# Opening of a megakernel: the first batch's head stage reordered among the weight preparation, and a value bias folded into the output bias

**Trace summary.** One profiled execution on the slowest core, in us unless ns is written; L12 is line 12 of the kernel. 1 busy time (PEld: TensorE's weight loads), 2 busy tenths in 40 slices (PEclk: granted clock), 3 DMA queues, 4 the chain that ended last, 5 costly groups with the idle time before them and its releaser, 6 DMA issues.

```text
span 1387.9 us, 19128 instructions
## 1 busy us (share of the span) xinstructions
PE 1107.7 (80%) x6612; PEld 793.2 (57%) x6612; DVE 878.0 (63%) x2237; ACT 597.4 (43%) x1274; POOL 465.3 (34%) x363
## 2 busy tenths in 40 slices
PE   3647798889887798877778798897878888887867
PEld 2534344444453443566566586685676676675756
DVE  3445776786777668538647658668637648558543
ACT  2211355445546346742632633634633623634611
POOL 2130230131131311304624526517405517517412
PEclk8856798898988789988999999999988999999978
DMA  3013113122213220021000000100110100100000
GB/s 117 1 42 57 25 44 57 24 73 47 36 43 90 37 54 32 1 77 38 31 1 17 31 17 1 77 32 20 47 54 1 47 16 0 45 15 30 0 30 16
DMA packets 25038, 49.27 MB, mean 36 GB/s; under 512 B 5248, under 2 KB 16128, under 8 KB 24960
## 3 DMA queue, kind: packets, MB, share of 16 engines
q1 hardware_dynamic: 18048, 39.88, 11.1%
q10 hardware_dynamic: 6912, 8.39, 1.8%
HBM read 27.02 MB, written 8.39 MB: 26 GB/s over the span
## 4 chain that ended last, share of the span: by engine, by line
PE 53%; DVE 22%; ACT 9%; issue 7%; POOL 4%; SPq 2%; DMA 1%; ACTq 0%; DVEq 0%; POOLq 0%
PE bank L1472 11%; PE bank L1473 9%; PE bank L1474 9%; PE bank L1690 4%; PE bank L1486 4%; PE bank L1583 4%; PE bank L1614 4%; DVE nmax L1213 3%; PE bank L1680 3%; PE bank L1672 2%; ACT prob L989 2%; DVE sumsq L1274 2%; DVE xn L1082 2%; POOL rnorm L792 1%; DVE rotated L1290 1%
## 5 line engine op out<-in xcount | busy, mean ns | idle before, releaser
L1213 DVE TENSOR_REDUCE nmax<-bank 128x1 f32<-128x512 f32 x256 | 168.1, 682 | 46.0 <-PE bank L1583 45.4
L937 ACT ACTIVATE p<-bank 128x512 f32<-128x512 f32 x256 | 146.2, 595 | 110.6 <-PE bank L1603 109.2
L792 POOL TENSOR_TENSOR rnorm<-sumsq_f,half_neg 128x16 f32<-128x16 f32 x32 | 92.9, 2904 | 276.1 <-DVE sumsq_f L1285 276.1
L810 POOL TENSOR_TENSOR prob<-prob,erec 128x512 f32<-128x512 f32 (+1 forms) x128 | 121.9, 954 | 158.1 <-DVE erec L1333 156.0
L1583 PE MATMUL bank<-kstack,qstack 48*128 48x512 f32 x256 | 124.9, 534 | 61.3 <-DVE nmax L1213 44.9
L1583 PEld LDWEIGHTS bank<-kstack,qstack 48*128 48x128 f32 x256 | 48.4, 204 | 149.7 <-DVE nmax L1213 96.9
L1603 PE MATMUL bank<-qstack,kstack 50*128 50x512 f32 x256 | 125.5, 528 | 0.5 <-ACT p L937 0.5
L1472 PE MATMUL bank<-wqkv_hi,hT_hi 128*128 128x512 f32 x192 | 87.4, 455 | 42.9 <-DVE hT_lo L1068 21.5
L1472 PE MATMUL bank<-fT_hi,w_hi 128*128 128x512 f32 x192 | 86.5, 450 | 11.9 <-DVE gelu L1427 10.4
L1680 PE MATMUL bank<-identx,prob 128*128 128x128 f32 x448 | 65.3, 285 | 32.7 <-ACT probT L1909 18.8
L729 POOL TENSOR_TENSOR vareps<-meanvar,ln_eps 128x4 f32<-128x4 f32 x16 | 3.2, 202 | 259.6 <-DVE meanvar L1077 259.5
(11 more groups left out here) (253 smaller groups left out, 2930.1 us busy)
## 6 DMA issues: line engine op xcount, KB each, us to landing
kstack<-kpT_hi SPq DMA_DIRECT2D x64, 64.0 KB, 2.3
qstack<-qpT_hi SPq DMA_DIRECT2D x64, 64.0 KB, 2.3
y_in<-stream SPq DMA_DIRECT2D x8, 512.0 KB, 4.7
r<-stream SPq DMA_DIRECT2D x8, 512.0 KB, 3.3
wqkv_raw<-in_wqkv SPq DMA_DIRECT2D x2, 1536.0 KB, 6.8
w_raw<-in_w SPq DMA_DIRECT2D x2, 1536.0 KB, 6.2
xb<-in_x ACTq DMA_DIRECT2D x4, 512.0 KB, 3.9
cb<-in_ctx ACTq DMA_DIRECT2D x4, 512.0 KB, 5.0
```

The source lines that it names most:

```text
L792: pool.tensor_tensor(rnorm[:], sumsq_f[:], half_neg[:], ALU.pow).then_inc(rnorm_done.sem, 1)
L810: pool.tensor_tensor(prob[:, c, :, lo:], prob[:, c, :, lo:], erec[:, n, :].unsqueeze(2).to_broadcast([P, 2, 2 * P - lo]), ALU.mult).then_i ...
L937: act.activation(p1[:, n % XRING, (k % XG) * SEQ:(k % XG + 1) * SEQ], bank[:, 5 + k % 2, :], ACT.Exp).then_inc(p1_done.sem, 1)
L1213: dve.tensor_reduce(nmax1[:, qt, col:col + 1], bank[:, 3 + i % 2, :], X_AXIS, ALU.max, negate=True).then_inc(nmax1_done.sem, 1)
```

**Old kernel.**

| what | us |
|---|---|
| time, median of 3 runs (1387.51 to 1397.28) | 1397.01 |
| the profiled execution's own time | 1389.73 |
| its span | 1387.9 |
| busy in the span: PE, DVE, ACT, POOL | 1107.7, 878.0, 597.4, 465.3 |
| first 26 us: PE, DVE busy; DMA share | 4.41, 9.48; 0.49 |
| 26 to 126 us: PE, DVE, POOL busy; granted clock | 58.56, 49.45, 21.81; 0.70 |
| 126 to 270 us: PE, DVE, POOL busy; granted clock | 122.34, 102.43, 24.34; 0.84 |

**Computes.**

```python
t  = tanh(g)
xn = layernorm(x)                                   # head stage "s"
s  = (xn @ Wq) @ (ctx @ Wk).T / sqrt(256)           # kernel: xn @ (Wq @ Wk.T) @ ctx.T
x1 = x + t_xattn[0] * (softmax(causal(s)) @ (ctx @ Wv))
x2 = x1 + t_ffn[0] * (mx_quantise(layernorm(x1)) @ mx_quantise(Wff).T + bff)
q  = layernorm(x2) @ w_q.T + b_q                    # stage "p"
k  = ctx @ w_k.T + b_k
v  = ctx @ w_v.T + b_v
x3 = x2 + t_xattn[1] * (softmax_16_heads(q, k) @ v @ out_w.T + out_b)   # stage "x"
```

**Modification.** The head of batch 0 gets a list of its own, `opening()`. In it the preparation of the weights is cut into steps (`w`) that stand between the head's steps, and each consumer waits for its own piece alone. The first three weights are loaded first, under a semaphore of their own; the rope tables go to the end of the load list. The value bias is no longer added to v: it is multiplied by the output weight once (`w_bv`, `w_fold`) and added, with the gate, to the output bias (`w_bias`). GpSimd's two additions (`x1b` in `s_ln`, `x2b` in `x_res`) now wait for the normalisation of the same tile on VectorE, and the slot of `x_res` moves from 45 to 50, behind that of the normalisation (49).

```diff
+def opening():
+
+
+    w = lambda *names: [("w", name, 0) for name in names]
+    s = lambda *names: [("s", name[:-1], 0, int(name[-1])) for name in names]
+    steps = [*s("ln0", "ct0", "ct1"), *w("wa", "wv", "ones"), *s("norm0", "xt0", "xt1"), *w("win"), *s("v0"), *w("q0"), *s("v1"), *w("q1"), *s("qa0", "qa1"),
+             *w("gate", "bv"), *s("s0", "pt0", "s1"), *w("fold"), *s("o0"), *w("q2"), *s("pt1", "s2", "o1"), *w("q3", "q4"), *s("pt2", "s3", "o2"), *w("bias"),
+             *s("pt3", "o3", "ln1")]
+    rest = chain(0)
+    steps += rest[rest.index(("s", "ln", 0, 1)) + 1:]
+    steps.insert(steps.index(("s", "grid", 0, 3)) + 1, ("w", "wout", 0))
+    steps.insert(steps.index(("s", "scale", 0)) + 1, ("w", "ff", 0))
+    return steps
+
+
 def sequence_a():
 
 
-    steps = [("s", "ln", 0, 0), *chain(0)]
+    steps = opening()
...
+
+                def load_piece(at, name, loaded):
                     sp.dma_start(piece(at, KD * DIM).rearrange("p (k n) -> p k n", k=KD),
-                                 io[name].rearrange("(k p) n -> p k n", p=P)).then_inc(const_loaded.sem, 16)
+                                 io[name].rearrange("(k p) n -> p k n", p=P)).then_inc(loaded.sem, 16)
+                load_piece(WQT, "wqT", first_loaded)
+                load_piece(WKT, "wkT", first_loaded)
+                load_piece(piece_at["wv"], "wv", first_loaded)
+                sp.dma_start(gates[:], io["gates"]).then_inc(const_loaded.sem, 16)
+                load_piece(WFF, "wff", const_loaded)
                 sp.dma_start(piece(piece_at["win"], KD * 3 * DIM).rearrange("p (k n) -> p k n", k=KD),
                              io["winT"].rearrange("(k p) n -> p k n", p=P)).then_inc(const_loaded.sem, 16)
                 sp.dma_start(bqk[:], io["bqk"]).then_inc(const_loaded.sem, 16)
-                sp.dma_start(bv[:], io["bv"]).then_inc(const_loaded.sem, 16)
+                for j in range(2):
+                    sp.dma_start(mixed[:, 0, :].rearrange("p (k j r) -> p k j r", k=4, j=2)[:, :, j, :],
+                                 io["bv"][:, j * P:(j + 1) * P].rearrange("p (k r) -> p k r", k=4)).then_inc(const_loaded.sem, 16)
                 sp.dma_start(fbias[:], io["fbias"]).then_inc(const_loaded.sem, 16)
                 sp.dma_start(obias[:], io["obias"]).then_inc(const_loaded.sem, 16)
...
+                sp.dma_start(rope_c0[:], io["rope_c"]).then_inc(param_loaded.sem, 16)
+                sp.dma_start(rope_s0[:], io["rope_s"]).then_inc(param_loaded.sem, 16)
+                sp.wait_ge(const_set.sem, 12)
...
                     reciprocal_root(s_vareps, s_rstd, it, n + 1, meanvar[:, :, 1], vareps[:], rstd[:])
                     if n == 1:
 
+                        pool.wait_ge(s_xn.sem, s_xn.at(it, 2))
+                        if it == 0:
+                            pool.wait_ge(seed_q.sem, 10)
                         pool.tensor_tensor(x1b[:], x1[:], fbias[:].unsqueeze(1).to_broadcast([P, TT, DIM]),
                                            ALU.add).then_inc(x1b_done.sem, 1)
 
@@ -764,17 +789,13 @@
                     reciprocal_root(p_vareps, p_rstd, it, 1, meanvar1[:, :, 1], vareps1[:], rstd1[:])
 
                 def x_res(it):
-                    pool.wait_ge(x2_done.sem, x2_done.at(it, 2))
+                    if it == 0:
+                        pool.wait_ge(seed_q.sem, 12)
+                    pool.wait_ge(p_xn_done.sem, p_xn_done.at(it, 1))
                     if it >= 2:
                         pool.wait_ge(stream_stored.sem, stream_stored.at(it - 1, 0))
                     pool.tensor_tensor(x2b[it % 2][:], x2[:], obias[:].unsqueeze(1).to_broadcast([P, TT, DIM]),
                                        ALU.add).then_inc(x2b_done.sem, 1)
-
-                def p_vp(it, tp):
-                    pool.wait_ge(v1_copied.sem, v1_copied.at(it, tp + 1))
-                    for t in range(2 * tp, 2 * tp + 2):
-                        last = pool.tensor_tensor(v1[:, it % 2, t, :, 0:XD], v1[:, it % 2, t, :, 0:XD], bv[:].rearrange("p (h d) -> p h d", d=XD), ALU.add)
-                    last.then_inc(v1_done.sem, 1)
 
                 def x_proj(it, n, parts, m):
...
-                pool.wait_ge(const_loaded.sem, 16 * 20)
-                pool.wait_ge(seed_q.sem, 11)
...
-                for name, parts, cols in PIECES:
+                def w_piece(name):
+                    n, parts, cols = PIECES[name]
                     act.activation(flat(parts[0]), stage_a[:, piece_at[name]:piece_at[name] + cols], ACT.Copy).then_inc(seed_hi.sem, 1)
-                for j in range(KD):
-                    act.wait_ge(wff_ready.sem, j + 1)
-                    act.activation(wff[0][:, j, :], bank[:, 2 + j, 0:DIM], ACT.Copy).then_inc(seed_hi.sem, 1)
+
+                def w_win(it):
+                    act.wait_ge(const_loaded.sem, 16 * 16)
+                    w_piece("win")
+
+                def w_wa(it):
+                    for m in range(KD):
+                        act.wait_ge(wa_ready.sem, m + 1)
+                        act.activation(stage_a[:, piece_at["wa"] + m * DIM:piece_at["wa"] + (m + 1) * DIM], bank[:, 5 + m, 0:DIM],
+                                       ACT.Copy, scale=DIM ** -0.5).then_inc(wa_scaled.sem, 1)
+                    act.wait_ge(wa_scaled.sem, KD)
+                    w_piece("wa")
+
+                def w_wv(it):
+                    act.wait_ge(first_loaded.sem, 48)
+                    w_piece("wv")
+
+                def w_gate(it):
+                    act.wait_ge(const_loaded.sem, 16 * 16)
+                    act.activation(tgate[:], gates[:], ACT.Tanh).then_inc(tgate_done.sem, 1)
+                    act.activation(bq4[:], bqk[:, 0, :], ACT.Copy, scale=XD ** -0.5).then_inc(tgate_done.sem, 1)
+
+                def w_bv(it):
+                    act.wait_ge(bv_fold.sem, 1)
+                    act.activation(mixed[:, 1, :], bank[:, 7, 0:DIM], ACT.Copy).then_inc(bv_fold.sem, 1)
+
+                def w_ff(it):
+                    for j in range(KD):
+                        act.wait_ge(wff_ready.sem, j + 1)
+                        act.activation(wff[0][:, j, :], bank[:, 2 + j, 0:DIM], ACT.Copy).then_inc(seed_hi.sem, 1)
 
...
+                sc = flat(x3)[:, 0:KD * DIM]
+                grid = step[:, 0:KD * DIM]
+
+                def w_scales(it):
+                    dve.wait_ge(const_loaded.sem, 16 * 16)
+                    block_scales(0, seed_q, wblk, am, qs, qr)
+
+                def w_scaled(it):
+                    dve.wait_ge(seed_q.sem, 3)
+                    dve.tensor_tensor(sc.rearrange("p (a n) -> p a n", n=BLK), wblk, qr.unsqueeze(2).to_broadcast([P, nb, BLK]),
+                                      ALU.mult).then_inc(seed_q.sem, 1)
+                    dve.wait_ge(seed_q.sem, 4)
+                    to_grid(4, 0, seed_q, sc, grid, 0)
+
+                def w_grid(it):
+                    to_grid(4, 0, seed_q, sc, grid, 1)
+                    to_grid(4, 0, seed_q, sc, grid, 2)
+
+                def w_round(it):
+                    to_grid(4, 0, seed_q, sc, grid, 3)
+
+                def w_dequant(it):
+                    dve.wait_ge(seed_q.sem, 8)
+                    dve.tensor_tensor(wblk, sc.rearrange("p (a n) -> p a n", n=BLK), qs.unsqueeze(2).to_broadcast([P, nb, BLK]),
+                                      ALU.mult).then_inc(seed_q.sem, 1)
+
+                def w_bias(it):
+                    dve.tensor_scalar(fbias[:], fbias[:], tgate[:, 1:2], None, ALU.mult).then_inc(seed_q.sem, 1)
+                    dve.tensor_scalar(obias[:], obias[:], tgate[:, 2:3], None, ALU.mult).then_inc(seed_q.sem, 1)
+                    dve.wait_ge(seed_q.sem, 11)
+                    dve.wait_ge(bv_fold.sem, 3)
+                    dve.scalar_tensor_tensor(out=obias[:], in0=bank[:, 4, 0:DIM], scalar=tgate[:, 2:3], in1=obias[:], op0=ALU.mult, op1=ALU.add).then_inc(seed_q.sem, 1)
+
+                def w_piece(name):
+                    n, parts, cols = PIECES[name]
+                    dve.wait_ge(seed_hi.sem, n)
                     dve.tensor_tensor(flat(parts[1]), stage_a[:, piece_at[name]:piece_at[name] + cols], flat(parts[0]).bitcast(F32),
                                       ALU.subtract).then_inc(seed_lo.sem, 1)
-                for j in range(KD):
-                    dve.wait_ge(seed_hi.sem, len(PIECES) + j + 1)
-                    dve.tensor_tensor(wff[1][:, j, :], bank[:, 2 + j, 0:DIM], wff[0][:, j, :].bitcast(F32), ALU.subtract).then_inc(seed_lo.sem, 1)
+
+                def w_ff(it):
+                    for j in range(KD):
+                        dve.wait_ge(seed_hi.sem, 4 + j)
+                        dve.tensor_tensor(wff[1][:, j, :], bank[:, 2 + j, 0:DIM], wff[0][:, j, :].bitcast(F32), ALU.subtract).then_inc(seed_lo.sem, 1)
+
+                def w_gate(it):
+                    dve.wait_ge(tgate_done.sem, 1)
...
-                pe.wait_ge(const_loaded.sem, 16 * 20)
-                for m in range(KD):
+
+                def w_wa(it):
```

(112 more changed lines are left out.)

8 lines of the change are left out of this document (removed).

**Predicted.** Where the change acts, one serial chain, not an engine, was taken to bound the kernel. The terms summed as 1397 - 10 - 8 - 2 = 1377, stated as 1376 us, range 1363 to 1389.

**After the run.** Faster: a run takes 1.4% less time than it did.

The changed kernel takes 1376.31 us (median; 1372.22 to 1380.20) against 1397.14 before: a ratio of 0.9864, 95% interval 0.9814 to 0.9913 (the quotient of the two medians is 0.985). Four executions stand behind each median.

A forecast was written before the change was run, and what follows sets the result against it.

The forecast's parts named there:

- The opening: Batch 0's head: transposes start near 8 us, first scores near 29 to 30 instead of 41.77; 12 us less 2, net 10.
- Nothing later absorbs it: After batch 0's head: the net 10 us lasts to the end, as batch 0's scores hang on this chain.
- GpSimd's two additions behind the normalise: Normalises no longer beside GpSimd's additions: 2 us, twice in batch 0, once in each of batches 1 to 3; 8 of 10 counted.
- The value bias off GpSimd: The bias additions taken from GpSimd bring perhaps 2 us.
- The strongest way to slower: Split ahead of the head on VectorE awaits a late weight, GpSimd's later additions delay every batch's scores: near 1412 us; slower 0.04.

**Why the prediction was right in its time and not in its parts.**

The main cause of the gain is the opening: batch 0's head starts before the weights are prepared, and the preparation fills gaps in it. With TensorE waiting for the last weight again, all preparation put back ahead of the head, and the rest of the change kept, the kernel took 1394.5 us, against 1376.3 with the change and 1395.3 without it. The first 16-head score, the point to which batch 0's head leads, stands at 93.86 us with the change and at 111.30 without it; it stood at 108.18 in that run. The order of its preparation was not quite the one before the change and brought the first transposes 2.4 us later than there, so up to that much of its loss is not the opening's.

The forecast was 1376 us, from three terms that add up to 1377, and 1376.3 was measured. That the total fits so closely is luck. By the medians the terms were off in both directions, and the granted clock had no place in the forecast: it averaged 0.882 with the change and 0.884 without, but with one part of the change alone, the waits of the additions, it fell to 0.8735, and that kernel was 7 us slower.

- **The opening, 12 us earlier at the first scores of the head, less 2 us given back, net 10.** The direction and the mechanism held. Undoing the opening cost 18.2 us as above, or 16.8 by the ratios to the kernel before (0.9984, and 0.9864 with the change): more than 10, also without the 2.4. The scores started at 28.07 us instead of 41.77 (13.7 earlier), and the normalise of x1 behind the attention was 14.0 earlier, so nothing was given back in these two executions. But the time between these two points was 18.8 to 21.6 us in the kernels without preparation steps there and 19.7 to 21.3 in those with them, so a loss of 1 or 2 us is not excluded.
- **"Nothing later absorbs it."** This step failed as a rule, and in the traces it was the clock and not a wait that took the lead. With the opening alone (GpSimd's two additions not waiting, and its additions to v back), the first 16-head score came 15.3 us earlier and the whole was only 5 us shorter (1390.8; ratio 0.9974, 0.9937 to 1.0011). Behind the first score TensorE was idle for 216 us in all, against 218 before: no wait took the lead back. It was busy 19 us longer for the same matmuls, at granted clocks of 0.84, 0.83 and 0.92 in the three stretches that follow instead of 0.86, 0.88 and 0.93. These are two single executions, the one before with a high clock for its kernel (0.891); the mean clocks of all executions, 0.879 and 0.884, point the same way. In the full change the lead of 17.4 us at the first score is also that of the whole span, 17.5.
- **GpSimd's two additions behind the normalise, 8 us.** The collision was real: four normalise operations took 3.46 us beside the addition and 1.38 without it (1.6 was forecast). In the times, taking the waits out of the changed kernel cost 3.8 us, or 4.9 at one clock (explained below) with a standard error of 2.0: smaller than forecast, though 8 is not excluded. In the trace, the way from the normalise of x1 to the first 16-head score took 44.5 us with the waits and 49.4 without, and TensorE was idle for 35.3 us instead of 38.6 in the score stage behind it. A part of each repair went to the next small operation, which now meets the addition (`qscale`, 1.19 us instead of 0.18). On the kernel before, the waits alone made the whole slower: 1403.1 us, ratio 1.0055 (1.0031 to 1.0078). There too TensorE's idle time in the score stage fell, from 44.3 us to 37.8, but its matmuls took 10.4 us longer, at a granted clock of 0.83 instead of 0.86.
- **The value bias off GpSimd, perhaps 2 us.** Probably too low: with GpSimd's additions to v put back the kernel took 1382.1, 5.8 us more (5.4 at one clock, with a standard error of 1.9; 3.8 by the ratios, 0.9891 and 0.9864). Beside them the last normalise of two batches took 3.03 us instead of 1.39, a collision of the same kind that the prediction did not look for.
- **The strongest way to slower**, a split that waits for a late weight and additions that hold up later scores, did not occur. Even with TensorE and VectorE made to wait for the last load, the kernel took 1377.1 us (median of three executions), and with the change TensorE's idle time behind the first score fell.

By the medians, then, the errors cancelled: 10 + 8 + 2 was forecast; taking out one part at a time from the changed kernel gives 18.2, 3.8 and 5.8. These add up to 27.8 and not to 20.8, but with a standard error of some 4 us that excess does not show that the parts depend on each other. In batch 0's head they do: the waits shorten the way from the normalise of x1 to the first 16-head score by 2.7 us on the kernel before and by 5.0 within the change.

Over 94 executions of the kernel before, the changed one and six variants, 0.01 more of mean granted clock goes with 7.3 us less. Set to one clock (0.883) by this line, the whole change is worth 21.6 us, the opening 9.1 alone and 16.5 within the change, the waits 1.8 and 4.9, and the bias folded into the output bias 5.4 within the change. These are estimates: the line shows that time and clock go together, with a spread of 3 us, but no run held the clock fixed, and the order of the steps may itself be what sets the clock. Why the mean clock differs between two orders of the same work, 0.8735 with the waits alone, stays open, and so does why the opening is worth less alone than within the change.

The Trainium skill, page "SBUF — State Buffer", section "SBUF: two separate sides", says that VectorE and GpSimd share one pair of ports under an exclusive lock: where a VectorE instruction needs the pair, whichever engine starts first keeps it for its whole instruction, and the other waits. The rows agree: beside an addition of 2.41 us that began at 63.28, four operations of 0.4 us that began at 63.35 took 3.46 us, and the longest operation of their line took 2.5. A reduction (`absmax`, 1.22 us) took no longer beside GpSimd's addition, from 50.80 us in the changed kernel, than after it, from 66.85 in the kernel before.

**What to carry to other kernels.**

A start that waits for all loads and all preparation is worth a list of its own: put first what the first stage needs, and lay the rest into its gaps. Here, taking this out again lost 17 to 18 us of 21, and the stage that took the preparation in was not visibly longer; done alone it brought only 5 us, 9 at one clock. Look in the trace for one operation whose duration varies in a kernel (0.4 to 2.5 us here), and for what another engine did beside it; moving that work away made the operation short here, but check which operation it meets next. A change worth a few microseconds in a loop that TensorE paces can vanish in the granted clock, or come out slower, as the waits alone did here: compare many executions with their clocks, and read TensorE's idle time and a place in the timeline besides the total.

**What the runs showed of the hardware.**

After a like gap of TensorE the clock fell to its lower level (0.50 of 2.4 GHz, 1.2 GHz) in both kernels, and it came back at very different times. Before, in one stage, TensorE was busy for 0.53 of 2 us, the clock was at the lower level from 560 to 562 us and full again by 564; after, at the same place of the program, it was busy for 1.01 of 2.5 us (1.5 us idle in either), and the clock stayed at the lower level until about 549 us although TensorE had no idle time from 537 on. The cause of the difference stays open. Windows of before, then of after:

```profile
556.00:558.00 2.00, 0.53 (x4) 0.49 (x6) 0.94 (x9) 2.00 (x12) 0.78 (x2) 1.00 0.00 0
560.00:562.00 2.00, 2.00 (x9) 1.59 (x9) 0.60 (x4) 2.00 (x8) 1.04 (x1) 0.50 0.00 0
564.00:566.00 2.00, 2.00 (x12) 0.98 (x8) 0.59 (x2) 2.00 (x8) 1.29 (x2) 1.00 0.00 0
```

```profile
531.00:533.50 2.50, 1.01 (x13) 0.75 (x9) 1.01 (x10) 2.25 (x9) 0.54 (x2) 1.00 0.01 2
537.00:541.00 4.00, 4.00 (x18) 1.73 (x16) 1.95 (x13) 3.35 (x12) 2.12 (x3) 0.50 0.01 2
545.00:549.00 4.00, 4.00 (x25) 1.57 (x22) 0.90 (x2) 1.68 (x3) 0.20 (x1) 0.52 0.02 4
549.00:553.00 4.00, 3.65 (x28) 2.90 (x28) 1.76 (x10) 0.53 (x3) 0.00 (x0) 1.00 0.00 0
```

In that stretch of the changed kernel eight matmuls of one kind took 1.93 us, and 1.06 at the full clock shortly before:

```profile
530.08 1.06 PE L1709 MATMUL bank<-p,v 128*32 128x512 f32 x8
540.14 1.93 PE L1709 MATMUL bank<-p,v 128*32 128x512 f32 x8
```

Forty executions of the kernel before lay between 1387.65 and 1407.42 us, at mean clocks of 0.875 to 0.894: a spread of 20 us, nearly as large as the whole change.
